# Block attention: the division by the softmax sums moved from P to the turned outputs of a pair of heads

**Profile.** One profiled execution on the slowest core, in us unless ns is written; L12 is line 12 of the kernel. 1 busy time (PEld: TensorE's weight loads), 2 busy tenths in 40 slices (PEclk: granted clock), 3 DMA queues, 4 the chain that ended last, 5 costly groups with the idle time before them and its releaser, 6 DMA issues. The chain is left out here.

```text
span 502.2 us, 7435 instructions; the slowest of 8 cores (491.5 to 502.2 us)
## 1 busy us (share of the span) xinstructions
PE 402.9 (80%) x2480; PEld 336.0 (67%) x2480; DVE 316.5 (63%) x780; ACT 245.7 (49%) x575; POOL 157.7 (31%) x100
## 2 busy tenths in 40 slices
PE   0799999756486788778549999567799968989995
PEld 0688888645374575656438788356688757979994
DVE  2555556644968489889372786589878625862243
ACT  2377675315455376677213344476655532653330
POOL 1266662011322132212100341077500000667860
PEclk9999999987587697798859999679899997899999
DMA  7910000029300000000060000293000008764001
GB/s 194 295 35 3 0 1 1 0 72 298 135 1 1 0 1 3 0 1 1 1 189 0 1 0 1 70 306 110 1 2 0 2 0 247 257 213 133 34 0 42
DMA packets 25061, 33.30 MB, mean 66 GB/s; under 512 B 4672, under 2 KB 15168, under 8 KB 24896
## 3 DMA queue, kind: packets, MB, share of 16 engines
q1 hardware_dynamic: 25024, 32.83, 21.0%
HBM read 32.30 MB, written 0.52 MB: 65 GB/s over the span
## 5 line engine op out<-in xcount | busy, mean ns | idle before, releaser
L844 POOL TENSOR_TENSOR bw_W_l<-bw_W_in,bw_W_h 128x1024 fp32r<-128x1024 f32 x12 | 28.5, 2376 | 76.5 <-DVE bw_W_h L840 76.5
L657 ACT ACTIVATE at_Pr<-at_Pr,at_least 128x128 f32<-128x128 f32 (+3 forms) x64 | 36.2, 566 | 29.7 <-DVE at_least L724 29.6
L717 DVE TENSOR_SCALAR at_Pr<-at_Pr,at_rden 128x128 f32<-128x128 f32 (+3 forms) x64 | 43.9, 686 | 0.0
L724 DVE CUSTOM_DVE_ANT_0 at_Pr<-at_S_bank,all_mask 128x128 f32<-128x128 f32 (+3 forms) x64 | 30.7, 480 | 18.6 <-PE at_S_bank L580 18.2
L1435 POOL TENSOR_TENSOR ew_Wd_l<-ew_Wd_in,ew_Wd_h 128x1024 fp32r<-128x1024 f32 x8 | 19.8, 2481 | 70.0 <-ACT ew_Wd_h L1425 70.0
L586 PE MATMUL at_T_bank<-all_ident,at_Pr 128*128 128x128 f32 x160 | 34.0, 317 | 7.3 <-DVE at_Pr L717 5.6
L1430 POOL TENSOR_TENSOR ew_W_l<-ew_W_in,ew_W_h 128x2048 fp32r<-128x2048 f32 x7 | 32.3, 4616 | 15.2 <-ACT ew_W_h L1420 15.2
L165 POOL TENSOR_TENSOR tok_E_l<-all_H,tok_E_h 128x512 fp32r<-128x512 f32 x16 | 21.3, 1333 | 45.4 <-ACT tok_E_h L325 24.6
L652 ACT COPY at_PT<-at_T_bank 128x128 f32<-128x128 f32 (+3 forms) x64 | 26.9, 422 | 16.2 <-PE at_T_bank L586 16.2
L1304 ACT ACTIVATE ba_Pr<-ba_Pr,ba_least 128x256 f32<-128x256 f32 (+1 forms) x32 | 19.7, 617 | 27.2 <-DVE ba_least L1340 27.1
L586 PEld LDWEIGHTS at_T_bank<-all_ident,at_Pr 128*128 128x128 f32 x160 | 22.1, 158 | 13.6 <-DVE at_Pr L717 11.1
(11 more groups left out here) (264 smaller groups left out, 1366.9 us busy)
## 6 DMA issues: line engine op xcount, KB each, us to landing
bw_W_in<-in_blk_w SPq DMA_DIRECT2D x6, 1024.0 KB, 15.7
bw_W_in<-in_blk_wo SPq DMA_DIRECT2D x8, 512.0 KB, 8.8
ew_W_in<-in_wg SPq DMA_DIRECT2D x8, 512.0 KB, 7.0
ew_W_in<-in_wu SPq DMA_DIRECT2D x8, 512.0 KB, 8.0
ew_Wd_in<-in_wd SPq DMA_DIRECT2D x8, 512.0 KB, 8.8
tok_W_in<-in_tok_w SPq DMA_DIRECT2D x1, 1536.0 KB, 13.5
aw_W_in<-in_attn_w SPq DMA_DIRECT2D x1, 1280.0 KB, 17.4
bp_norm<-in_blk_norm SPq DMA_DIRECT2D x1, 1280.0 KB, 7.3
```

The source lines that it names most:

```text
L657: act.activation(Pr[s % NP][:, 0:n], Pr[s % NP][:, 0:n], ACT.Exp, bias=least[:, one], scale=-1.0, accum_out=den[:, one])\
L717: dve.tensor_scalar(Pr[w % NP][:, 0:n], Pr[w % NP][:, 0:n], rden[:, one], None, ALU.mult).then_inc(p_norm, 1)
L724: dve.tensor_tensor_reduce(out=Pr[s % NP][:, 0:n], in0=S_bank[s % 2][:, 0:n], in1=mask[:, SEQ - n:SEQ], scale=-SCALE, scalar=-MASKED, op0= ...
L844: pool.tensor_tensor(self.piece(self.W_l, i), self.piece(self.W_in, i), self.piece(self.W_h, i).bitcast(F32), ALU.subtract).then_inc(self. ...
```

**Timings so far.**

| what | value |
|---|---|
| time, median of 3 runs (lowest to highest) | 503.43 us (503.27 to 504.17) |
| span of the profiled execution, slowest of 8 cores (core 0) | 502.2 us |
| spans of the 8 cores | 491.5 to 502.2 us |
| busy: PE, DVE, ACT, POOL | 402.9, 316.5, 245.7, 157.7 us |
| block attention in the span | about 322 to 412 us |

**Reference program.**

```python
h = token_layers(x)                        # 4 causal layers, 4 x 512 x 512
h = h + attention16x32(layernorm(h))
return h + block(layernorm(h))

def block(x):                              # S = 512, D = 512, H = 16 heads, KV = 4, DH = 128
    h = rmsnorm(x, ln1_w)
    q, k, v = h @ wq, h @ wk, h @ wv
    q, k = rope(rmsnorm(q, qnorm_w)), rope(rmsnorm(k, knorm_w))
    k, v = repeat(k, 4), repeat(v, 4)
    scores = einsum('bhqd,bhkd->bhqk', q, k) / sqrt(DH)
    scores = where(causal, scores, finfo(float32).min)
    attn = softmax(scores)
    o = einsum('bhqk,bhkd->bhqd', attn, v)
    x1 = x + o @ wo
    return x1 + moe(rmsnorm(x1, ln2_w))    # 8 experts of width 256, the best 2 of each row
```

**Patch.** P is no longer multiplied by `rden` before the turn; the exponentials are turned and multiplied by V as they are. Since the outputs have the rows along the free dimension, the reciprocals are needed along it too: `spread` transposes each head's column of `rden`, repeated over 128 columns, into the second half of the pair's O bank. ScalarE copies that half to SBUF (`O_n`, which lies in the tile `ew.unused`), VectorE multiplies it by the outputs into the same place, and `O_h` and `O_l` are then made from `O_n`, one step later than before. The reciprocal is taken for two heads at once, and `den` and `rden` have eight columns instead of four. The Square of the first rows, which writes `ew.unused`, waits for the last `O_h` and `O_l`.

```diff
--- before.py
+++ after.py
@@ -1188,7 +1188,7 @@
     TURN, LOWER, APPLY, OUT = 3, 4, 5, 8
     PAIR, PAIRS = 2, 2
     EXPERT = 14
-    NP = 4
+    NP, ND = 4, 8
     WO = 8
     WH = HQ // WO
     FIRST_PART = 4
@@ -1200,12 +1200,15 @@
         PT_l = [m.sb(f"PT_l{i}", [P, QT, PAIR, P], F32R) for i in range(PAIRS)]
         O_h = [m.sb(f"O_h{i}", [P, PAIR * P], F32R) for i in range(PAIRS)]
         O_l = [m.sb(f"O_l{i}", [P, PAIR * P], F32R) for i in range(PAIRS)]
-        least, den, rden = m.sb("least", [P, NP]), m.sb("den", [P, NP]), m.sb("rden", [P, NP])
+
+        O_n = [ew.unused[:, bass.ts(i, PAIR * P)] for i in range(PAIRS)]
+        least, den, rden = m.sb("least", [P, NP]), m.sb("den", [P, ND]), m.sb("rden", [P, ND])
         S_bank, T_bank, O_bank = ([m.bank(f"{x}_bank{i}") for i in range(2)] for x in "STO")
         Y_bank = [m.bank(f"Y_bank{i}") for i in range(SLOTS)]
 
         w_in, w_hi, w_lo = [m.sem(f"w_in{i}") for i in range(WO)], m.sem("w_hi"), m.sem("w_lo")
-        s_done, s_masked, p_done, rden_ok, p_norm = m.sem("s_done"), m.sem("s_masked"), m.sem("p_done"), m.sem("rden_ok"), m.sem("p_norm")
+        s_done, s_masked, p_done, rden_ok = m.sem("s_done"), m.sem("s_masked"), m.sem("p_done"), m.sem("rden_ok")
+        r_done, r_out, o_norm = m.sem("r_done"), m.sem("r_out"), m.sem("o_norm")
         pt_done, pt_hi, pt_lo, pv_done = m.sem("pt_done"), m.sem("pt_hi"), m.sem("pt_lo"), m.sem("pv_done")
         o_hi, o_lo, wo_done, out_done, added = m.sem("o_hi"), m.sem("o_lo"), m.sem("wo_done"), m.sem("out_done"), m.sem("added")
         block = ctx.enter_context(nc.Block())
@@ -1256,18 +1259,26 @@
                     .then_inc(s_done, 1)
 
             def turn(w):
-                pe.wait_ge(p_norm, w + 1)
+                pe.wait_ge(p_done, w + 1)
                 pe.wait_ge(pt_lo, max(w - 1, 0))
                 for k in range(keys(w) // P):
                     mm = pe.transpose(T_bank[w % 2][:, bass.ts(k, P)], Pr[w % NP][:, bass.ts(k, P)], ident[:])
                 mm.then_inc(pt_done, 1)
+
+            def spread(f):
+                pe.wait_ge(rden_ok, f + 1)
+                for i in range(PAIR):
+                    w = f * PAIR + i
+                    each = rden[:, w % ND:w % ND + 1].to_broadcast([P, P])
+                    mm = pe.transpose(O_bank[f % PAIRS][:, bass.ts(PAIR + i, P)], each, ident[:])
+                mm.then_inc(r_done, 1)
 
             def apply(f):
                 w = f * PAIR
                 g = w % HQ // R
                 last = keys(w) // P - 1
                 pe.wait_ge(pt_lo, w + PAIR)
-                pe.wait_ge(o_lo, max(f - PAIRS + 1, 0))
+                pe.wait_ge(o_norm, max(f - PAIRS + 1, 0))
                 for k in range(last + 1):
                     v = bass.ts(g, DH)
                     rows = lambda x: x[f % PAIRS][:, k].rearrange("p h n -> p (h n)")
@@ -1289,6 +1300,7 @@
                     turn(s - TURN)
                 if (f := pair_at(s)) is not None:
                     apply(f)
+                    spread(f)
                 if 0 <= s - OUT < U:
                     out(s - OUT)
 
@@ -1300,18 +1312,22 @@
                 if s < U:
                     n, one = keys(s), slice(s % NP, s % NP + 1)
                     act.wait_ge(s_masked, s + 1)
-                    act.wait_ge(rden_ok, max(s - NP + 1, 0))
-                    act.activation(Pr[s % NP][:, 0:n], Pr[s % NP][:, 0:n], ACT.Exp, bias=least[:, one], scale=-1.0, accum_out=den[:, one])\
+                    act.wait_ge(rden_ok, max((s - ND) // PAIR + 1, 0))
+                    act.activation(Pr[s % NP][:, 0:n], Pr[s % NP][:, 0:n], ACT.Exp, bias=least[:, one], scale=-1.0, accum_out=den[:, s % ND:s % ND + 1])\
                        .then_inc(p_done, 1)
                 if 0 <= s - TURN < U:
                     w = s - TURN
                     act.wait_ge(pt_done, w + 1)
                     act.wait_ge(pv_done, max(w // PAIR - PAIRS + 1, 0))
                     act.copy(turned(PT_h, w), blocks(T_bank[w % 2], w)).then_inc(pt_hi, 1)
+                if (f := pair_at(s - 1)) is not None:
+                    act.wait_ge(o_norm, f + 1)
+                    act.wait_ge(wo_done, max(PAIR * (f - PAIRS + 1), 0))
+                    act.copy(O_h[f % PAIRS][:], O_n[f % PAIRS]).then_inc(o_hi, 1)
                 if (f := pair_at(s)) is not None:
-                    act.wait_ge(pv_done, f + 1)
-                    act.wait_ge(wo_done, max(PAIR * (f - PAIRS + 1), 0))
-                    act.copy(O_h[f % PAIRS][:], O_bank[f % PAIRS][:, 0:PAIR * P]).then_inc(o_hi, 1)
+                    act.wait_ge(r_done, f + 1)
+                    act.wait_ge(o_lo, max(f - PAIRS + 1, 0))
+                    act.copy(O_n[f % PAIRS], O_bank[f % PAIRS][:, PAIR * P:]).then_inc(r_out, 1)
                 if 0 <= s - FIRST_PART < WO:
                     w = bass.ts(s - FIRST_PART, WH)
                     act.wait_ge(w_in[s - FIRST_PART], 16)
@@ -1323,6 +1339,8 @@
             slots(slot)
             for t in range(SLOTS):
                 act.wait_ge(added, t + 1)
+                act.wait_ge(o_hi, U // PAIR)
+                act.wait_ge(o_lo, U // PAIR)
                 act.wait_ge(ew.squared, t)
                 act.activation(ew.unused[:], own.X[:, t], ACT.Square, accum_out=ew.ssx[:, t:t + 1]).then_inc(ew.squared, 1)
             act.wait_ge(ew.squared, SLOTS)
@@ -1339,23 +1357,25 @@
                     dve.wait_ge(pt_done, max(s - NP + 1, 0))
                     dve.tensor_tensor_reduce(out=Pr[s % NP][:, 0:n], in0=S_bank[s % 2][:, 0:n], in1=masks.tables[s // HQ][:], scale=-SCALE,
                                              scalar=-MASKED, op0=ALU.add, op1=ALU.min, accum_out=least[:, s % NP:s % NP + 1]).then_inc(s_masked, 1)
-                if 0 <= s - 2 < U:
-                    w = s - 2
-                    n, one = keys(w), slice(w % NP, w % NP + 1)
-                    dve.wait_ge(rden_ok, w + 1)
-                    dve.tensor_scalar(Pr[w % NP][:, 0:n], Pr[w % NP][:, 0:n], rden[:, one], None, ALU.mult).then_inc(p_norm, 1)
                 if 0 <= s - LOWER < U:
                     w = s - LOWER
                     dve.wait_ge(pt_hi, w + 1)
                     dve.tensor_tensor(turned(PT_l, w), blocks(T_bank[w % 2], w), turned(PT_h, w).bitcast(F32), ALU.subtract).then_inc(pt_lo, 1)
-                if 0 <= s - 1 < U:
-                    w = s - 1
-                    one = slice(w % NP, w % NP + 1)
-                    dve.wait_ge(p_done, w + 1)
-                    dve.reciprocal(rden[:, one], den[:, one]).then_inc(rden_ok, 1)
+                if 0 < s <= U and s % PAIR == 0:
+                    w = s - PAIR
+                    two = bass.ds(w % ND, PAIR)
+                    dve.wait_ge(p_done, w + PAIR)
+                    dve.wait_ge(r_done, max((w - ND) // PAIR + 1, 0))
+                    dve.reciprocal(rden[:, two], den[:, two]).then_inc(rden_ok, 1)
                 if (f := pair_at(s)) is not None:
+                    dve.wait_ge(pv_done, f + 1)
+                    dve.wait_ge(r_out, f + 1)
+                    dve.tensor_tensor(O_n[f % PAIRS], O_bank[f % PAIRS][:, 0:PAIR * P], O_n[f % PAIRS], ALU.mult).then_inc(o_norm, 1)
+                if (f := pair_at(s - 1)) is not None:
                     dve.wait_ge(o_hi, f + 1)
-                    dve.tensor_tensor(O_l[f % PAIRS][:], O_bank[f % PAIRS][:, 0:PAIR * P], O_h[f % PAIRS][:].bitcast(F32), ALU.subtract).then_inc(o_lo, 1)
+                    dve.wait_ge(o_norm, f + 1)
+                    dve.wait_ge(wo_done, max(PAIR * (f - PAIRS + 1), 0))
+                    dve.tensor_tensor(O_l[f % PAIRS][:], O_n[f % PAIRS], O_h[f % PAIRS][:].bitcast(F32), ALU.subtract).then_inc(o_lo, 1)
                 if s >= OUT and (s - OUT) % HQ == HQ - 1:
                     t = (s - OUT) // HQ
                     dve.wait_ge(wo_done, (t + 1) * HQ)
```

**Effect.**

| | before | after |
|---|---|---|
| time, median (lowest to highest) | 503.35 us (502.68 to 504.17), 4 runs | 506.85 us (506.13 to 507.80), 4 runs |
| span of the profiled execution, slowest core | 502.2 us | 504.4 us (core 5) |
| block attention, the 8 cores | 84.5 to 88.6 us | 91.0 to 92.5 us |

The account below looks back on a forecast made before the run. In block attention VectorE was taken to set the pace of the first half and TensorE to bind the second. The sum was 503.4 - 4.5 + 2.0 + 1.2 = 502.1 us; predicted 502.0, range 498.5 to 505.0.

Parts of the forecast that it names:

- the first half: Block attention with 256 keys a head, where VectorE sets the pace: removing the multiplies of P gains 4.5 us.
- the tail: End of block attention, last product to last O_l: a spread, copy and multiply longer, about 1.2 us lost after slack.
- that floor: Slots 4 to 11: ScalarE's copies allow no less than about 2.0 us each, 16 us against 20.2 before.
- O_l waiting for GpSimd: First half: O_l reads two SBUF tiles and is stretched, so once a pair VectorE still waits; no separate size given.
- ScalarE's second copy: Block attention: a second copy per pair, 0.26 us pitch, beside the weight copies of 1.05 us.
- The second half: Block attention where TensorE binds: two more transposes a pair cost 0.22 us, 2.0 us lost over nine pairs.
- The way to slower: Block attention: stretched O_l holds the next mask, first half gains only 1.5 us, kernel 505.0 us; slower given 0.28.

**Why the prediction was wrong.**

The forecast was 502.0 us, 0.3% faster, by a gain of 4.5 us in the first half of block attention and losses of 2.0 us in the second and 1.2 us in the tail. The kernel takes 506.85 us against 503.35, a ratio of 1.0069 (1.0047 to 1.0091). In the profiled executions block attention grew from 85.3 to 92.4 us (median of the cores). Gains in us below are differences of such ratios to the kernel before, times 503.4; each is uncertain by about 2 us.

**The main cause.** Taking the multiply of P away is worth a great deal, 12.2 us (with nothing else changed, ratio 0.9757). What was put in its place costs 15.7 us. The largest single part of that is that O_l is now made from two SBUF tiles while GpSimd splits weights, and waits for GpSimd to finish. With the product written back to the O bank instead, so that O_l reads one operand from PSUM, and the same instructions in the same order, O_l took 0.42 us instead of 0.82 on average and the kernel 501.44 us (ratio 0.9925), 7.2 us less. The second part is ScalarE's order: with O_h copied ahead of the exponential instead of behind it, the kernel took 503.59 us (0.9983), 4.3 us less. With both it took 496.46 us (0.9869), 10.1 us less than the change and 1.3% below the kernel before. The change is slower because of where the product is kept and when it is copied, not because of dividing the outputs.

**The step that failed: the gain of 4.5 us in the first half.** The prediction let ScalarE's copies set 2.0 us a step in steps 4 to 11, 16 us in all against 20.2 before. On core 5 the steps 0 to 21 took 49.2 us after the change against 47.5 before, a loss of 1.7 us. Three things were wrong with the sum.

First, the steps did not come down to that floor. From VectorE's mask of step 4 to that of step 12 the changed kernel took 19.97 us on core 5, and the kernel with the product in PSUM 15.95. What held the steps above the floor was O_l waiting for GpSimd, which the prediction had named, once a pair, and then left out of the sum. In the changed kernel four of the 16 O_l on core 5 took 1.09 to 2.83 us, all of them in the first half, and the rest 0.41 to 0.43. The one at step 15 took 2.83 us and ended just after GpSimd's operation (357.61 and 357.33 us); with O_h copied earlier it started 0.8 us earlier in relation to that operation, took 3.60 us and still ended just after it. With the product in PSUM it took 0.42 us in the middle of the same operation, and the steps 14 to 21, which the change had lengthened from 18.9 to 22.6 us, took 18.8. The Trainium skill, page "SBUF — State Buffer", section "Who interferes with whom", says that a VectorE instruction with two SBUF inputs contends with a GpSimd instruction that reads SBUF, and that one with at most one SBUF input outside the 2-port modes does not. The traces agree, 2.83 us against 0.42 for O_l at the same step of the two kernels.

Second, the floor itself was too high: with the product in PSUM and O_h copied first, and both of ScalarE's copies still there, the same eight steps took 15.11 us.

Third, the 20.2 us of before were those of the slower cores. Cores 0, 5 and 7 took 20.2 to 20.3 us for these steps and the other five 17.2, while every core took 19.9 to 20.0 after the change. Against most cores there was less to gain, and the change lost 2.8 us.

**A term was missing: the second wait for ScalarE.** Before, VectorE stood in front of O_l in every other step, 11.8 us in all (core 5). The change makes it stand in every step, 18.0 us until the reciprocals are copied and 15.6 us until O_h is there, each time ahead of the next mask, which ScalarE's next exponential needs. The prediction priced ScalarE's second copy as busy time alone, 0.26 us. With O_h ahead of the exponential the wait for O_h fell to 1.9 us (that for the reciprocals rose to 20.0), and the steps 0 to 14 took 23.7 us instead of 26.6 and the steps 21 to 31 26.8 instead of 28.7. Where a stretched O_l stood behind the wait, at step 15, the two together held the next mask for 5.4 us; with the wait alone, as with the product in PSUM, the steps 14 to 21 took no longer than before.

**The second half: the step had its price, but not for the reason given.** The prediction charged 0.22 us a pair for the added transposes where TensorE binds, 2.0 us for nine pairs. Five of these pairs lie between steps 21 and 31, 1.1 us by that price, and these steps lost 1.9 us (28.7 against 26.8). That was the late O_h: with O_h ahead of the exponential and all the transposes left in, they took 26.8 us, as before the change. With the transposes alone left out they still took 28.0 us, and the whole kernel 508.58 us, no less than the change. TensorE was not the only bound there before either: with just the multiply of P gone, the same products took 25.5 us. In that kernel, and in the one with O_h first, TensorE's records leave no gap in these steps, and the difference of 1.3 us is what the ten transposes come to, 0.26 us a pair. So the price of a transpose was about right. It does not show in the comparison with before, because the removed multiply had cost these steps as much. That the forecast's 2.0 us came near a measured 1.9 is luck.

**The tail** was forecast at 1.2 us and took 1.0 us more (15.0 against 14.0 us).

**The way to slower** that the prediction gave, the stretched O_l holding the next mask with 505.0 us, was the mechanism that came true, but without the second wait it was still too mild, and it was given as the less likely one. It still had the first half gain 1.5 us, where core 5 lost 1.7.

What stays open: 5.6 us lie between the version with both repairs and the one with the multiply simply left out (0.9869 against 0.9757). Leaving the reciprocals' copy, its wait and the transposes out of the version with the product in PSUM gained 3.1 us, with intervals that overlap, and brought steps 21 to 31 and the tail to the times of the kernel without the multiply (25.5 and 13.1 us); how the 5.6 us divide is not shown. Nor was it tried why cores 0, 5 and 7 of before ran block attention 3 us longer at a lower granted clock, or why what follows it took 1 to 3 us longer on three of its cores. As the metric takes the slowest core, these make the kernel's loss (3.5 us) smaller than that of block attention (7 us between the medians of the cores).

**What to carry to other kernels.**

When an instruction that waits for GpSimd is removed, look at what each instruction of the new chain reads: a subtraction that took 0.42 us beside GpSimd with one operand in PSUM took up to 3.60 us once both operands lay in SBUF. Keep an intermediate product in the bank it came from. On an engine that takes its work in order, price a new hand-off by what stands ahead of and behind it in both queues, not by the busy time of the copy, and put the copy that another engine waits for ahead of the long work of its step. A stage whose records show TensorE 98% busy (26.37 of 26.80 us) can still get shorter with the same products (25.49 us), so ask what the other engines do beside it before calling TensorE its bound. And compare the cores of the kernel before with each other: a row of the slowest core can promise a gain that most cores do not have.

**What the runs showed of the hardware.**

- A VectorE subtraction of 128x256 with both operands in SBUF took 2.83 and 3.60 us beside a GpSimd subtraction of 4.52 us and ended 0.28 us after it both times; the same subtraction with one operand in PSUM took 0.42 us. VectorE multiplied a PSUM operand by an SBUF one and wrote the product back over the first in 0.43 us, as fast as into SBUF (0.425 us).
- GpSimd's subtraction of weights was not seen to hold a VectorE instruction with one operand in PSUM: O_l took 0.40 to 0.43 us in all 16 places on core 5 of the kernel before, of the one without the multiply and of the one with the product in PSUM.
- Cores of one execution of one kernel can differ in the granted clock of a stage and in its time: over block attention before, core 5 was granted 0.92 and took 87.8 us, core 1 0.97 and 84.5 us. Without the multiplies core 5 was granted 0.96 and took 75.95 us, with TensorE busy for 71.1. That the clock is the cause of the difference between the cores is not shown. Core 5 and core 1 of before, then core 5 without the multiplies (stretch, its length, busy us of PE, PEld, DVE, ACT and POOL with their instructions, granted clock, DMA share, GB/s):

```profile
320.10:407.93 87.83, 75.72 (x427) 62.78 (x426) 67.01 (x177) 50.61 (x124) 26.46 (x12) 0.92 0.24 70
...
317.39:401.89 84.50, 72.53 (x427) 60.03 (x426) 65.88 (x177) 50.60 (x124) 26.60 (x12) 0.97 0.23 72
...
321.99:397.94 75.95, 71.12 (x427) 61.01 (x426) 42.59 (x145) 49.35 (x124) 26.19 (x12) 0.96 0.27 81
```
